# Spreading the per-query maximum through DRAM instead of through transposes

**Trace summary.** How to read it: one execution, slowest core, us unless ns; L and a number is a source line. 1 busy time by engine, 2 the same in 40 slices (tenths; PEclk the granted TensorE clock), 3 DMA queues, 4 the chain that set the end, 5 groups by cost and what they waited for, 6 DMA issues and landing times.

```text
span 1633.9 us, 23055 instructions
## 1 busy us (share of the span) xinstructions
PE 1614.2 (99%) x8884; PEld 1388.4 (85%) x8884; DVE 1249.4 (76%) x1683; ACT 896.4 (55%) x998; POOL 694.6 (43%) x325
## 2 busy tenths in 40 slices
PE   8999999999999999999999999999999999999997
PEld 7889999899999989998888887888888888888876
DVE  5777787787877878788798978867676776867873
ACT  4336454655556555556655565555555555555654
POOL 5004344444444444344444534334344343444566
PEclk9999999999999999999999999999999999999999
DMA  9445444554536455465435555343434334343344
GB/s 259 138 146 158 135 115 140 161 143 121 177 110 168 136 163 151 132 182 156 149 124 161 181 200 167 99 134 117 133 99 140 112 117 135 101 138 110 123 150 146
DMA packets 186028, 233.90 MB, mean 143 GB/s; under 512 B 75328, under 2 KB 145856, under 8 KB 185920
## 3 DMA queue, kind: packets, MB, share of 16 engines
q1 hardware_dynamic: 185920, 232.43, 46.8%
HBM read 182.03 MB, written 33.59 MB: 132 GB/s over the span
## 4 chain that ended last, share of the span: by engine, by line
PE 92%; DVE 5%; issue 1%; ACT 1%; DMA 1%; POOL 0%; POOLq 0%; ACTq 0%; DVEq 0%
PE ps_s L793 47%; PE ps_acc L965 21%; PE ps_acc L941 7%; PE ps_acc L943 7%; PE ps_acc L942 7%; PE ps_s L818 1%; DVE slots L1327 1%; DVE slots L1379 1%; DVE run L1343 1%; DMA adj<-in_adj_dram 1%; PE ps_s L924 0%; PE ps_s L930 0%; DVE ebuf L1406 0%; DVE accs L1465 0%; ACT slots L1160 0%
## 5 line engine op out<-in xcount | busy, mean ns | idle before, releaser
L724 POOL TENSOR_TENSOR probs_lo<-slots,probs_hi 128x1024 fp32r<-128x1024 f32 x256 | 645.0, 2522 | 909.1 <-ACT probs_hi L1082 908.9
L793 PE MATMUL ps_s<-q_split,keys_hi 128*128 128x512 f32 x2048 | 645.3, 396 | 5.2 <-DVE keys_lo L1272 1.4
L1160 ACT ACTIVATE slots<-slots 128x1024 f32<-128x1024 f32 x256 | 271.4, 1060 | 563.7 <-DVE slots L1379 563.6
L1327 DVE TENSOR_TENSOR slots<-ps_s,mask 128x512 f32<-128x512 f32 x512 | 345.8, 687 | 203.1 <-PE ps_s L793 199.9
L793 PEld LDWEIGHTS ps_s<-q_split,keys_hi 128*128 128x128 f32 x2048 | 371.9, 188 | 86.6 <-DVE q_split L1272 7.3
L793 PE MATMUL ps_s<-q_split,keys_lo 128*128 128x512 f32 x1024 | 403.7, 394 | 0.0
L965 PE MATMUL ps_acc<-probs_hi,vring 128*128 128x512 f32 x1024 | 321.8, 395 | 0.5 <-issue 0.5
L1379 DVE TENSOR_TENSOR slots<-slots,ps_s 128x1024 f32<-128x1024 f32 x256 | 308.9, 1210 | 8.2 <-PE ps_s L930 8.1
L1343 DVE TENSOR_TENSOR run<-run,slots 128x1024 f32<-128x1024 f32 x220 | 308.9, 1404 | 0.9
L941 PE MATMUL ps_acc<-vring,probs_hi 128*128 128x258 f32 x1024 | 291.2, 284 | 0.0
L943 PE MATMUL ps_acc<-vring,probs_lo 128*128 128x258 f32 x1024 | 290.0, 283 | 0.0
(11 more groups left out here) (150 smaller groups left out, 882.0 us busy)
## 6 DMA issues: line engine op xcount, KB each, us to landing
vring<-v_kept SPq DMA_DIRECT2D x128, 514.0 KB, 3.4
vring<-rows_kept SPq DMA_DIRECT2D x112, 512.0 KB, 3.4
adj<-in_adj_dram SPq DMA_DIRECT2D x64, 256.0 KB, 3.8
v_kept<-vring SPq DMA_DIRECT2D x16, 514.0 KB, 3.8
rows_max<-in_L_gnn_masked_x_dram SPq DMA_DIRECT2D x16, 512.0 KB, 4.7
rows_kept<-vring SPq DMA_DIRECT2D x16, 512.0 KB, 4.0
xslab<-in_x_dram SPq DMA_DIRECT2D x8, 512.0 KB, 8.6
e_kept<-ebuf SPq DMA_DIRECT2D x8, 512.0 KB, 3.7
```

Of the source, the lines that this page charges most:

```text
L724: nc.gpsimd.tensor_tensor(probs_lo[:, SLOT[g]], pair_slot(g), f32(probs_hi[:, g % RING]), ALU.subtract).then_inc(p_lo, 1)
L793: last = nc.tensor.matmul(dst, lhs(i, h), rhs(j, h), start=n == 0, stop=n == len(terms) - 1)
L1160: nc.scalar.activation(pair_slot(g), pair_slot(g), ACT.Exp).then_inc(exped, 1)
L1327: nc.vector.tensor_tensor(slots[:, SLOT[g], par * QB:(par + 1) * QB], bank(n), mask[:, place % 2, par], ALU.add).then_inc(bank_done, 1)
```

**Timings so far.**

| what | value |
|---|---|
| time, median of 3 runs | 1634.85 us (1633.94 to 1635.02) |
| time of the profiled execution | 1635.75 us |
| its span | 1633.9 us |
| TensorE matmuls busy | 1614.2 us (99%) |
| VectorE busy | 1249.4 us (76%) |
| ScalarE busy | 896.4 us (55%) |
| GpSimd busy | 694.6 us (43%) |
| granted TensorE clock, mean | 0.999 |
| chain that ended last | TensorE 92%, VectorE 5% |

**Reference program.**

```python
def _L0_gnn_ref(adj_matrix, x, masked_x, Wlq, Wlk, Wlv, blv, Wgq, Wgk, Wgv, bgv, Wes, Wev, bev):
    ...
    local_scores = lQ @ lK.T * scale
    local_scores = jnp.where(adj_matrix, local_scores, jnp.float32(-1000000000.0))
    global_scores = gQ @ gK.T * scale
    max_score = jnp.maximum(jnp.max(local_scores, axis=1, keepdims=True), jnp.maximum(global_scores, es))
    le = jnp.exp(local_scores - max_score)
    ge = jnp.exp(global_scores - max_score)
    ee = jnp.exp(es - max_score)
    denom = jnp.sum(le, axis=-1, keepdims=True) + ge + ee
    res = le / denom @ lV + ge / denom * gV + ee / denom * eV
    x_recon = jnp.maximum(res, masked_x)
    return x_recon

def _L1_gnn_ref(neuron_states, adjacency, Wq, Wk, Wv):
    ...
    scores = jnp.where(mask, q @ k.T, NEG)
    attn = jax.nn.softmax(scores, axis=1)
    attn = jnp.where(mask, attn, 0.0)
    return attn @ v
x = _layernorm(x + _L0_gnn_ref(adj, x, ...), axis=-1)
x = _layernorm(x + _L1_gnn_ref(x, adj, ...), axis=-1)
```

**Patch.** For 15 of the 17 parts (all but the first and the last) the maximum per query is no longer spread by the second set of transposes. SyncE's queue stores the 512 maxima as a row in DRAM, waits for that store and for the last shift of the part before, and loads the row back to all 128 partitions; the shifts of these parts read that copy in SBUF instead of the PSUM bank. The first set of transposes and the reduction move from the end of a step to its start, ahead of that step's product on TensorE and ahead of its first shift on VectorE. The maximum of the two halves is taken in place in the running maximum, whose transposes then read it there.

```diff
--- before.py
+++ after.py
@@ -204,6 +204,21 @@
     if step == STEPS - 6:
         return EARLY
     return s if s not in (EARLY, PARTS - 1) else None
+
+
+def by_transposes(s):
+
+    return s in (0, PARTS - 1)
+
+
+def max_steps(s):
+
+    return sum(2 if k < BLOCKS or k == EARLY + 1 else 1 for k in range(s))
+
+
+def joined_first(s):
+
+    return s > 1 and s != PARTS - 1
 
 
 class Banks:
@@ -283,9 +298,9 @@
         mask = place("mask", [P, 2, 2, QB], BF16)
         adj8 = place("adj8", [P, 2, 4 * QB], U8)
         run = place("run", [P, 2 * QB], F32)
-        run_one_at = top[0]
-        run_one = place("run_one", [P, QB], F32)
-        max_rows = place("max_rows", [P, QT, P], F32, [run_one_at])
+        max_at = top[0]
+        max_bc = place("max_bc", [P, QB], F32)
+        max_rows = place("max_rows", [P, QT, P], F32, [max_at])
         accs_at = top[0]
         accs = place("accs", [P, QT, W], F32)
         w_v = place("w_v", [P, 2, H, D], F32R, [accs_at])
@@ -352,6 +367,7 @@
 
         x1 = nc.dram_tensor("x1_rows", (N, D), F32).ap()
         v_kept = nc.dram_tensor("v_kept", (PAIRS, P, 2 * ROW), F32).ap()
+        max_kept = nc.dram_tensor("max_kept", (PARTS, QB), F32).ap()
         lo_kept = nc.dram_tensor("lo_kept", (BLOCKS, P, QT * D), F32).ap()
         rows_kept = nc.dram_tensor("rows_kept", (PAIRS, P, 4 * D), F32).ap()
         e_kept = nc.dram_tensor("e_kept", (BLOCKS, P, QT * D), F32).ap()
@@ -419,6 +435,8 @@
         max_step = sem("max_step")
         max_set = sem("max_set")
         t2_mm = sem("t2_mm")
+        out_max = sem("out_max")
+        in_max = sem("in_max")
         diff_set = sem("diff_set")
         max_diff_set = sem("max_diff_set")
         factor_set = sem("factor_set")
@@ -586,6 +604,15 @@
                     sp.wait_ge(ring_columns, 2 * i + 2)
                 sp.dma_start(rows_kept[i], f32(vring[:, k, 0:4 * D])).then_inc(out_split[k], 16)
 
+            def spread_max(s):
+
+                sp.wait_ge(max_step, max_steps(s + 1))
+                values = late_max if s == EARLY + 1 else row_max
+                sp.dma_start(max_kept[s].rearrange("(j p) -> p j", p=P), values[:], allow_slow_non_contiguous=True).then_inc(out_max, 16)
+                sp.wait_ge(shifted, FIRST[s])
+                sp.wait_ge(out_max, 16 * s)
+                sp.dma_start(max_bc[:], max_kept[s].rearrange("(o q) -> o q", o=1).to_broadcast([P, QB])).then_inc(in_max, 16)
+
             def store_edge(b):
                 sp.wait_ge(bank_done, banks.number("edge", b, QT - 1) + 1)
                 sp.dma_start(e_kept[b], ebuf[:]).then_inc(out_e, 16)
@@ -600,7 +627,7 @@
                 if b <= BLOCKS:
                     wait_past(sp, rows_used, b)
                     if b == BLOCKS:
-                        sp.wait_ge(run_set, EARLY + 2)
+                        sp.wait_ge(t1_mm, EARLY + 2)
                 else:
                     sp.wait_ge(bank_done, banks.number("out", b, QT - 1) + 1)
                 sp.dma_start(rows_of(rows_max), block_rows(masked_x if b < BLOCKS else x1, b)).then_inc(in_rows, 16)
@@ -626,6 +653,8 @@
                     store_split(t)
                 if t % 2 == 0 and 4 <= t + LEAD + 2 < TOTAL:
                     load_adj((t + LEAD + 2) // 2)
+                if joined_at(t) is not None and not by_transposes(joined_at(t)):
+                    spread_max(joined_at(t))
                 if values_at(t - 1) is not None:
                     store_v(values_at(t - 1))
                 if t == -LEAD:
@@ -919,13 +948,16 @@
 
             def max_transposes(s):
                 pe.wait_ge(run_set, s + 1)
-                wait_past(pe, shifted, FIRST[s])
+                wait_past(pe, max_step, max_steps(s))
+                if s == 1:
+                    pe.wait_ge(shifted, FIRST[s])
+                most = run_of(FIRST[s])
                 for j in range(QT):
-                    last = nc.tensor.transpose(ps_m[:, j * P:(j + 1) * P], run_one[:, j * P:(j + 1) * P], ident[:])
+                    last = nc.tensor.transpose(ps_m[:, j * P:(j + 1) * P], most[:, j * P:(j + 1) * P], ident[:])
                 last.then_inc(t1_mm, 1)
 
             def max_broadcast(s):
-                pe.wait_ge(max_set, s + 1)
+                pe.wait_ge(max_set, 1 if s == 0 else 2)
                 for j in range(QT):
                     last = nc.tensor.transpose(ps_m[:, j * P:(j + 1) * P], max_rows[:, j], ident[:])
                 last.then_inc(t2_mm, 1)
@@ -1009,6 +1041,9 @@
                          lambda k, h: w_ev[:, k, h]).then_inc(bank_mm, 1)
 
             def step(t):
+                joined = joined_at(t)
+                if joined is not None and joined_first(joined):
+                    max_transposes(joined)
                 if 0 <= t < STEPS:
                     values_product(t)
                 elif STEPS <= t < TOTAL - 2:
@@ -1017,7 +1052,7 @@
                     turned_product(t)
                 elif t == TOTAL - 1:
                     last_turned_products()
-                if broadcast_at(t) is not None:
+                if broadcast_at(t) is not None and by_transposes(broadcast_at(t)):
                     max_broadcast(broadcast_at(t))
                 if keys_at(t) and t < STEPS:
                     key_products(*keys_at(t))
@@ -1031,8 +1066,8 @@
                     out_product(s, tile + 1)
                 if queries_at(t):
                     query_products(queries_at(t))
-                if joined_at(t) is not None:
-                    max_transposes(joined_at(t))
+                if joined is not None and not joined_first(joined):
+                    max_transposes(joined)
                 if values_at(t) is not None:
                     value_products(values_at(t))
                 if scored_at(t) is not None:
@@ -1343,11 +1378,12 @@
                     nc.vector.tensor_tensor(most[:], most[:], pair_slot(g), ALU.max).then_inc(run_step, 1)
                 if g == END[s] - 1:
                     dve.wait_ge(run_step, RUN_DONE[g])
-                    nc.vector.tensor_tensor(run_one[:], most[:, 0:QB], most[:, QB:2 * QB], ALU.max).then_inc(run_set, 1)
+                    nc.vector.tensor_tensor(most[:, 0:QB], most[:, 0:QB], most[:, QB:2 * QB], ALU.max).then_inc(run_set, 1)
 
             def set_max(s):
                 dve.wait_ge(t1_mm, s + 1)
-                most, done = (late_max if s == EARLY + 1 else row_max), 2 * min(s, BLOCKS) + max(s - BLOCKS, 0) + (s > EARLY + 1)
+                most, done = (late_max if s == EARLY + 1 else row_max), max_steps(s)
+                wait_past(dve, out_max, 16 * min(s - 1, PARTS - 2))
                 nc.vector.tensor_reduce(most[:], ps_m.rearrange("p (j k) -> p j k", j=QT), AX.X, ALU.max
                                         ).then_inc(max_step, 1)
                 if s < BLOCKS:
@@ -1361,8 +1397,9 @@
                     dve.wait_ge(max_step, done + 2)
                 else:
                     dve.wait_ge(max_step, done + 1)
-                spread = most[:].rearrange("p (j o) -> p j o", o=1).to_broadcast([P, QT, P])
-                nc.vector.tensor_copy(max_rows[:], spread).then_inc(max_set, 1)
+                if by_transposes(s):
+                    spread = most[:].rearrange("p (j o) -> p j o", o=1).to_broadcast([P, QT, P])
+                    nc.vector.tensor_copy(max_rows[:], spread).then_inc(max_set, 1)
                 if s < BLOCKS:
                     wait_past(dve, dot_exped, s)
                     nc.vector.tensor_tensor(dot_diff[:], dots[:, s],
@@ -1373,8 +1410,11 @@
 
             def shift_scores(g):
                 if g in FIRST:
-                    dve.wait_ge(t2_mm, part_of(g) + 1)
-                by = ps_m.rearrange("p (o q) -> p o q", o=1).to_broadcast([P, 2, QB])
+                    if by_transposes(part_of(g)):
+                        dve.wait_ge(t2_mm, 1 if g == 0 else 2)
+                    else:
+                        dve.wait_ge(in_max, 16 * part_of(g))
+                by = (ps_m if by_transposes(part_of(g)) else max_bc[:]).rearrange("p (o q) -> p o q", o=1).to_broadcast([P, 2, QB])
                 s = pair_slot(g).rearrange("p (two q) -> p two q", two=2)
                 nc.vector.tensor_tensor(s, s, by, ALU.subtract).then_inc(shifted, 1)
 
@@ -1589,6 +1629,9 @@
                     mask_scores(s)
                     if max_first:
                         running_max(s)
+                joined = joined_at(t)
+                if joined is not None and joined_first(joined):
+                    set_max(joined)
                 for p in shifts[:1]:
                     shift_scores(p)
                 if LATE <= t + 1 < STEPS + PAIRS:
@@ -1610,8 +1653,8 @@
                     running_max(s)
                 for p in shifts[1:]:
                     shift_scores(p)
-                if joined_at(t) is not None:
-                    set_max(joined_at(t))
+                if joined is not None and not joined_first(joined):
+                    set_max(joined)
```

**Outcome.** The edit cost 8.5% of the run time.

| what | before | after |
|---|---|---|
| time, median | 1634.93 us | 1774.32 us (1768.46 to 1779.88) |
| ratio | | 1.0851, interval 1.0833 to 1.0869 |
| span of the profiled execution | 1633.9 us | 1766.6 us |
| TensorE busy, idle in the span | 1614.2, 19.7 us | 1647.8, 118.8 us |
| VectorE busy | 1249.4 us | 1417.7 us |

The kernel became 139 us slower. Idle time of TensorE grew by 99.1 us and its busy time by 33.6 us, although 60 transposes are gone; together that is the 132.7 us by which the span grew.

A forecast was written before the change was run, and what follows sets the result against it. TensorE, busy for 99% of the span, was taken to bound the kernel; dropping 15 sets of transposes at 0.35 us saves 5.3 us, with the transfers hidden, giving 1629.6 us from 1634.93, range 1626.5 to 1640.

The forecast's parts named there:

- the second transposes are worth their full time on TensorE: At block boundaries on TensorE, busy 99% of the span: dropping 15 second sets of transposes at 0.35 us each saves 5.3 us.
- the maximum would be ready about 1 us after the last score eviction: At a block boundary: last score eviction ends about 499.05 us; with transposes one place forward, the maximum is ready near 500.
- two transfers would come to some 8 us: Store then broadcast load, off TensorE: with issue some 8 us, so the maximum arrives at about 508, before the shift's 508.86.
- strongest objection: Store scatters single elements: 8.4 + 3.4 us, maximum 2.9 us late, 15 boundaries cost 33 us less 5.3, about 1663; slower 0.18.
- a reserve of 0.7 us before the product: Behind the shift: GpSimd's first low part estimated done at 515.3 us, the product needing it starts at 515.99; reserve 0.7 us.
- nothing changes for the shift but its start: At the shift on VectorE: the forecast treated only its start, no later than the present 508.86 us, behind a running maximum.

**Why the prediction was wrong.**

The forecast was 1629.6 us, 5 us faster; the kernel took 1774.3, 139 us slower. The main cause: the 2 KB row is stored as 512 single elements of 4 bytes, and this store lands only after 8.6 us, at each of 15 boundaries, with VectorE waiting behind it. With the same bytes stored in runs of 16, the store landed in 1.4 us and the kernel took 1661.8 us in place of 1774.3: 112 of the 139 us lost. The second cause: the shift's maximum now comes from SBUF, so both its operands do, and GpSimd holds it up. It shows in the mean of a shift, 1777 ns against 1210, and with the 16-byte store, where a shift still took 1728 ns, the kernel was still 27 us slower than before.

- That the second transposes are worth their full time on TensorE, 15 x 0.35 = 5.3 us: right in kind and near in size. Without them (and without VectorE's copy that fed them), with no transfers and with the shifts still reading PSUM, the kernel took 1628.4 us against 1635.4, 7.0 us (the interval of the ratio allows 4.4 to 9.2).
- That the maximum would be ready about 1 us after the last score eviction: it took 2.2 us at the boundary read. The small maximum of 128 x 4, two operands in SBUF, took 1.55 us while GpSimd was busy, against 0.16 in the kernel before. At a boundary of the second layer, which has no such instruction, it took 0.6 us.
- That two transfers would come to some 8 us, since those of 256 to 514 KB land in 3.4 to 3.8: this is the step that failed first. The store was sized by bytes, and it was its form that counted. Store and load landed in 8.6 and 6.1 us, 14.7 in place of 8. The prediction's strongest objection put the store at 8.4 us, after an element-wise load of 1 KB in the trace before. That this came so near is in part luck: the loads of 128 and 256 KB queued just ahead of that one took 7.8 to 9.6 us, so its 8.4 us may owe as much to a full queue as to its form.
- That a late maximum would cost only what exceeds a reserve of 0.7 us before the product, so that the objection came to 1663 us: too little twice. At the boundary read the first shift came 7.4 us late and not 2.9, and the cost did not wait for that product. VectorE, waiting at the shift, stopped emptying score banks, TensorE idled 3.9 and 2.3 us, and its granted clock was then at 0.50, the lower of its two levels (1.2 GHz), for some 10 us. Of the 132.7 us by which the span grew, 99.1 are idle time of TensorE. Its busy time grew by 33.6 us, although it fell by 7.3 in the run that only left the second sets out; so by estimate about 41 us went to slower work.
- That nothing changes for the shift but its start: this step was missing. The prediction did not look at where the operand lies. With both sets of transposes in their old places and a copy of the maximum into SBUF, read by all shifts, the kernel took 1694.3 us and a shift 1800 ns. VectorE's busy time rose from 1249 to 1487 us there (the copies are 11.7 of it), and TensorE's idle time from 19.7 to 64.4. The trace before already held a sign: a difference of 128 x 8 with both operands in SBUF, 0.15 us at its shortest, took 2.38 us beside GpSimd.

The Trainium skill, "SBUF — State Buffer", section "Who interferes with whom", says that a VectorE instruction with two SBUF inputs contends with a GpSimd instruction that reads SBUF, that the port pair they share is an exclusive lock, and that a VectorE instruction with at most one SBUF input, outside the 2-port modes, does not contend. The traces agree: a shift with one operand in PSUM took 1.21 us within a stretch of GpSimd work, one with both in SBUF took 2.45 us and ended about 1.1 us behind GpSimd.

The Trainium skill, "DMA: Bandwidth & Descriptors", section "Specifications", says that transfers need at least 512 bytes for line rate and that below it the engines read, modify and write. That would speak against both stores, and the measurement parts them: 8.6 us for runs of 4 bytes, 1.4 us for runs of 16. No run here shows the reading and modifying itself.

What stays open: how the last 27 us divide between the shifts, the moved work and what is left of the transfers (VectorE still waited 8.8 us for the loads there). No run has the move forward with shifts from PSUM, since the moved transposes write the bank that the last shift of the part before still reads; it wasn't tried. Where in the chip the 8.6 us of the small store are spent isn't shown either.

**What to carry to other kernels.**

Size a transfer by the number and length of its runs as well as by its bytes, and look in the trace for a row of the same form, then at what was queued ahead of it. Lay a small row out so that each partition writes its values side by side; the row then lies in another order, and no run here measured putting it back. Before an operand is moved from PSUM to SBUF, look at what GpSimd does in that stretch: here an instruction took 2.45 us in place of 1.21 although its shape stayed the same. A wait put into one engine's program delays everything that stands behind it there: a wait of 8 us on VectorE left TensorE without work for 3.9 and 2.3 us, and TensorE paid again while its granted clock was at 0.50.

**What the runs showed of the hardware that was not expected.**

The store of 512 single elements was already out of the engines' records long before it counted as landed. At the first boundary it is issued at 207.08 us. Its 2 KB show as DMA work in the stretch from 208 to 209 and nothing after, up to the load's issue at 215.55, which waited for the landing (kernel after; the last two columns of the windows are DMA share and GB/s):

```profile
207.08 0.37 SPq L611 DMA_DIRECT2D max_kept<-row_max  x1
215.55 0.32 SPq L614 DMA_DIRECT2D max_bc<-max_kept  x1
...
208.00:209.00 1.00, 1.00 (x7) 0.84 (x7) 1.00 (x1) 0.00 (x0) 1.00 (x1) 1.00 0.25 2
209.00:210.00 1.00, 1.00 (x11) 1.00 (x10) 1.00 (x3) 0.00 (x0) 0.33 (x1) 1.00 0.00 0
...
214.00:215.00 1.00, 1.00 (x9) 0.91 (x8) 0.00 (x0) 0.00 (x0) 0.00 (x0) 1.00 0.00 0
```

So a DMA queue that looks idle in the trace can still have a landing outstanding, here for some 6 us. A load queued behind such a store landed in 9.4 us, in place of 6.1 when it was issued after the store's landing.
